# Moving the seam of attention and FFN, the weight lows and the opening of a two-layer block

### Which function is being tuned?

```python
# attention: LN with gain and bias, q k v projections, rope, causal softmax
x = (h - mu) * rsqrt(var + EPS) * ln_g + ln_b
q = rope((x @ wq.T + bq).reshape(b, s, 16, 128))
k = rope((x @ wk.T + bk).reshape(b, s, 16, 128))
v = (x @ wv.T + bv).reshape(b, s, 16, 128)
attn = softmax(where(causal, -inf, einsum('bihd,bjhd->bhij', q, k) / sqrt(128)))
o = einsum('bhij,bjhd->bihd', attn, v).reshape(b, s, 2048)
return o @ wo.T + bo + residual
# FFN: two 4-bit codes per byte, value = NVFP4_LUT[code] * scale of its block of 32
gate, up = xt @ Wg.T, xt @ Wu.T          # Wg, Wu: 2048 x 256
inter = gelu_tanh(gate) * up
out = inter @ Wd.T                       # Wd: 256 x 2048
# then linear attention and the table FFN (inner size 688)
```

### What was edited?

- Opening: the second product (w = 1) of units 0 and 1 goes to `o_bank`. The waits for gain and bias of the norm have a semaphore of their own; the first product waits for one half (128 features) of the input at a time; half of the other batch's statistics and its norm factors come later in VectorE's order.
- Weight lows: VectorE makes all 1024 columns of the 16 heads' pieces; GpSimd's part and ScalarE's rescaling stay only for the two pieces of the second layer.
- FP4: VectorE takes apart two pieces at a time as 32-bit words, and high and low are made for both nibbles in one instruction.
- Seam: the turned input of the FFN, its first weights and the gate and up products of its first tile are placed among the last attention steps on every engine.

Cut to its core:

```diff
-POOL_COLS = 3 * D
 RESIDUAL_STEPS = {9: 0, 12: 1}
 X0_NORM_AT = {0: (OTHER, "nrm"), 6: (FIRST, "xa"), 11: (OTHER, "xa")}
-BYTES_AT = (27, 28, 29, 31)
+BYTES_AT = (26, 27, 28, 29)
...
+UNPACK_AT = {1: 2, 3: 3, 5: 4, 8: 5}
...
-        w32 = [rr, rope]
-        bits = [prob[:, 0, i, :].bitcast(U8).rearrange("p (e n) -> p e n", n=Q_COLS) for i in range(NIBBLES)]
+        w32 = [rope, rr]
+        bits = [a.rearrange("p e n -> p (e n)").bitcast(U8).rearrange("p (e i n) -> p e i n", i=2, n=Q_COLS)
+                for a in (xa[:, 0:TPB, :], turned[:, 1, 0:2, :], prob[:, 0, 0:2, :], prob[:, 0, 2:4, :])]
+
+        def bits_of(pair):
+
+            return bits[pair if pair < 2 else 2 + pair % 2]
...
-            return min(j, HEADS), max(j - 1, 0)
+            return min(j, HEADS), max(j - HEADS, 0)
...
-            return (proj_bank, S_bank[0])[c] if (phase, b) == (1, 0) else side_bank[c]
+            return proj_bank if (phase, b) == (1, 0) else side_bank[c]
...
+        def qk_bank(u, w):
+
+            return o_bank if u < 2 and w else proj_bank
...
-                n = POOL_COLS if j < HEADS else W_COLS
-                pool.tensor_tensor(w_low(j)[:, 0:n], stage[:, j % 4, 0:n], w_high(j)[:, 0:n], ALU.subtract).then_inc(g_wl, 1)
+                pool.tensor_tensor(w_low(j), stage[:, j % 4, :], w_high(j), ALU.subtract).then_inc(g_wl, 1)
...
-                pool.wait_ge(d_bits, 2 * j + 2)
+                pool.wait_ge(d_bits, 2 * (j // 2) + 2)
                 if j >= 2:
-                    pool.wait_ge(d_fl, NIBBLES * (j - 1))
+                    pool.wait_ge(d_fl, j - 1)
                 for c in range(NIBBLES):
-                    code = bits[j % 2][:, c, :].bitcast(FP8)
+                    code = bits_of(j // 2)[:, c, j % 2, :].bitcast(FP8)
                     pool.tensor_tensor(w32[j % 2][:, c, :], code, scl[:, j % 4, :], ALU.mult).then_inc(g_w32, 1)
...
-                act.dma_start(dst[:, :], src).then_inc(s_small, 16)
+                act.dma_start(dst[:, :], src).then_inc(s_ln if dst in (ln_g, ln_b) else s_small, 16)
...
-                n = POOL_COLS if 0 < j < HEADS else W_COLS
-                for cols in (slice(0, n), slice(n, W_COLS))[:1 if n == W_COLS else 2]:
-                    last = act.activation(w_high(j)[:, cols], stage[:, j % 4, cols], ACT.Copy, scale=W_SCALE)
-                if j:
-                    last = act.activation(stage[:, j % 4, 0:n], stage[:, j % 4, 0:n], ACT.Copy, scale=W_SCALE)
+                last = act.activation(w_high(j), stage[:, j % 4, :], ACT.Copy, scale=W_SCALE)
+                if j >= HEADS:
+                    last = act.activation(stage[:, j % 4, :], stage[:, j % 4, :], ACT.Copy, scale=W_SCALE)
                 last.then_inc(a_wh, 1)
...
-                for c in range(NIBBLES):
-                    act.wait_ge(g_w32, NIBBLES * j + c + 1)
-                    act.activation(fh[w][:, c, cols], w32[j % 2][:, c, :], ACT.Copy, scale=W_SCALE * FP4_AS_FP8).then_inc(a_fh, 1)
+                act.wait_ge(g_w32, NIBBLES * (j + 1))
+                act.activation(fh[w][:, :, cols], w32[j % 2][:, :, :], ACT.Copy, scale=W_SCALE * FP4_AS_FP8).then_inc(a_fh, 1)
...
+                if s == UNITS + 1:
+                    gate_of(0, ACT.Gelu_apprx_tanh)
                 step(s)
                 if s in BYTES_AT:
                     to_bytes(BYTES_AT.index(s))
                     for e in range(2):
                         spread_entry(2 * BYTES_AT.index(s) + e)
-                if s == UNITS:
+                if s == UNITS - 1:
+                    high_xT(1, 0, (0,))
                     act.wait_ge(t_proj, 2 * UNITS)
                     high_fp4(0)
-                    high_xT(1, 0)
-            act.wait_ge(t_v, UNITS)
-            high_fp4(1)
+                if s == UNITS:
+                    high_xT(1, 0, (1,))
+                    act.wait_ge(t_v, UNITS)
+                    high_fp4(1)
...
-                cols = slice(POOL_COLS if j else 0, W_COLS)
                 dve.wait_ge(a_wh, j + 1)
-                dve.scalar_tensor_tensor(out=w_low(j)[:, cols], in0=stage[:, j % 4, cols], scalar=W_SCALE,
-                                         in1=w_high(j)[:, cols], op0=ALU.mult, op1=ALU.subtract).then_inc(d_wl, 1)
+                dve.scalar_tensor_tensor(out=w_low(j), in0=stage[:, j % 4, :], scalar=W_SCALE, in1=w_high(j),
+                                         op0=ALU.mult, op1=ALU.subtract).then_inc(d_wl, 1)
...
-            spread0(FIRST)
+            spread0(FIRST, range(TPB))
+            dve.wait_ge(s_ln, 16 * 2)
+            for v in (ln_g, ln_b):
+                dve.tensor_scalar(v[:, :], v[:, :], X_SCALE, None, ALU.mult).then_inc(d_vec, 1)
             first_norm()
             low_w(0)
-            dve.wait_ge(s_small, 16 * 5)
-            for v, scale in ((ln_g, X_SCALE), (ln_b, X_SCALE), (bias_v, P_SCALE), (bias_q, X_SCALE * W_SCALE),
-                             (bias_k, X_SCALE * W_SCALE)):
-                dve.tensor_scalar(v[:, :], v[:, :], scale, None, ALU.mult).then_inc(d_vec, 1)
-            dve.wait_ge(d_vec, 5)
+            dve.wait_ge(d_vec, 2)
             turned_x0(FIRST)
             low_xT0(FIRST)
-            spread0(OTHER)
+            dve.wait_ge(s_small, 16 * 3)
+            for v, scale in ((bias_v, P_SCALE), (bias_q, X_SCALE * W_SCALE), (bias_k, X_SCALE * W_SCALE)):
+                dve.tensor_scalar(v[:, :], v[:, :], scale, None, ALU.mult).then_inc(d_vec, 1)
+            spread0(OTHER, range(2))
             dve.wait_ge(s_rope, 16)
-
-            def unpacked(j):
-
-                r = byte[:, j % 4, :].bitcast(U16)
-                low, high, sign = (bits[j % 2][:, i, :].bitcast(U16) for i in range(3))
-                dve.wait_ge(a_byte, j + 1)
-                if j >= 2:
-                    dve.wait_ge(g_w32, NIBBLES * (j - 1))
-                dve.tensor_scalar(low, r, 2, 0x1C1C, ALU.logical_shift_left, ALU.bitwise_and)
-                dve.tensor_scalar(sign, r, 4, 0x8080, ALU.logical_shift_left, ALU.bitwise_and)
-                dve.tensor_scalar(high, r, 2, 0x1C1C, ALU.logical_shift_right, ALU.bitwise_and).then_inc(d_bits, 1)
-
-            def signed(j):
-
-                r = byte[:, j % 4, :].bitcast(U16)
-                low, high, sign = (bits[j % 2][:, i, :].bitcast(U16) for i in range(3))
-                dve.wait_ge(d_bits, 2 * j + 1)
+            dve.wait_ge(d_vec, 5)
...
+            def fields(pair):
+
+                r = byte[:, 2 * (pair % 2):2 * (pair % 2) + 2, :].rearrange("p i n -> p (i n)").bitcast(I32)
+                return [r] + [bits_of(pair)[:, e, :, :].rearrange("p i n -> p (i n)").bitcast(I32) for e in range(3)]
+
+            def unpacked(pair):
+
+                r, low, high, sign = fields(pair)
+                dve.wait_ge(a_byte, 2 * pair + 2)
+                if pair >= 2:
+                    dve.wait_ge(g_w32, 2 * NIBBLES * (pair - 1))
+                dve.tensor_scalar(low, r, 2, 0x1C1C1C1C, ALU.logical_shift_left, ALU.bitwise_and)
+                dve.tensor_scalar(sign, r, 4, -0x7F7F7F80, ALU.logical_shift_left, ALU.bitwise_and)
+                dve.tensor_scalar(high, r, 2, 0x1C1C1C1C, ALU.logical_shift_right, ALU.bitwise_and).then_inc(d_bits, 1)
...
-                    other_norms()
+                    spread0(OTHER, range(2, TPB))
                 if s - 1 in X0_TURN_AT:
                     low_xT0(OTHER, (X0_TURN_AT[s - 1],))
                 prepare(s)
+                if s == -2:
+                    other_norms()
...
-                if s == UNITS - 1:
-                    dve.wait_ge(t_pv, UNITS - 1)
+                if s == UNITS - 3:
                     unpacked(0)
                     signed(0)
+                if s == UNITS - 1:
+                    low_xT(1, 0, (0,))
+                    low_fp4(0)
                 if s == UNITS:
+                    low_xT(1, 0, (1,))
+                    dve.wait_ge(g_rot, 2 * UNITS)
                     unpacked(1)
                     signed(1)
-                    low_fp4(0)
-                    low_xT(1, 0)
-            low_fp4(1)
-            unpacked(2)
-            signed(2)
+                    low_fp4(1)
+            product_of(0)
...
-                if u or w:
+                if u == 1:
+                    pe.wait_ge(d_rope, 1 + w)
+                if u >= 2:
                     pe.wait_ge(d_rope, 2 * u + w)
                 if w == 1 and u - 2 in X0_TURN_AT:
                     pe.wait_ge(d_xT, KC + X0_TURN_AT[u - 2] + 1)
-                if u in (0, GROUP) and w == 0:
-                    pe.wait_ge(d_xTl, (place(b) + 1) * KC)
+                if u == GROUP and w == 0:
+                    pe.wait_ge(d_xTl, 2 * KC)
                 if is_new(u) and w == 0:
                     lows_done(h)
                 for c in range(KC):
                     ws = of_head(h, w, c)
                     xs = [a[:, c, b * S:(b + 1) * S] for a in (xTh, xTl)]
-                    last = product(proj_bank[:, :], ws, xs, c == 0, c == KC - 1)
```

(124 more changed lines are left out.)

1 line of the change is left out of this document (added).

### Where does the old version spend its time?

One profiled execution on the slowest core, in us unless ns is written; L12 is line 12 of the kernel. 1 busy time (PEld: TensorE's weight loads), 2 busy tenths in 40 slices (PEclk: granted clock), 3 DMA queues, 4 the chain that ended last, 5 costly groups with the idle time before them and its releaser, 6 DMA issues.

```text
span 617.0 us, 11526 instructions
## 1 busy us (share of the span) xinstructions
PE 539.3 (87%) x4178; PEld 363.9 (59%) x4186; DVE 493.5 (80%) x973; ACT 398.4 (65%) x885; POOL 400.5 (65%) x350
## 2 busy tenths in 40 slices
PE   6569899989899999999987788989999889987992
PEld 2246566656566666666655444545698667654771
DVE  6599999989899888899988989976746966767463
ACT  3497689778777797668887564646776456535230
POOL 1799889899998889888883568822223542434232
PEclk9899999999999999999998999999999998999997
DMA  7155444635454335664344234122010000000001
GB/s 282 35 116 120 108 92 119 101 72 133 74 129 82 69 66 82 170 97 70 68 79 97 93 104 127 44 69 66 16 36 1 1 2 1 1 1 1 1 7 63
DMA packets 98409, 44.64 MB, mean 72 GB/s; under 512 B 88240, under 2 KB 90672, under 8 KB 98352
## 3 DMA queue, kind: packets, MB, share of 16 engines
q1 hardware_dynamic: 97360, 43.35, 30.9%
q10 hardware_dynamic: 992, 0.55, 0.3%
HBM read 21.86 MB, written 1.05 MB: 37 GB/s over the span
## 4 chain that ended last, share of the span: by engine, by line
PE 44%; DVE 24%; POOL 13%; issue 9%; ACT 7%; DMA 2%; SPq 0%; ACTq 0%; POOLq 0%; DVEq 0%
PE bank L1503 39%; PE bank L1670 4%; DVE parts L1105 2%; POOL rr L527 2%; POOL qkl L556 2%; POOL rr L526 2%; DVE w_all_l L1234 2%; POOL qkl L534 2%; DVE nmax L1083 1%; DVE turned L1282 1%; DVE turned L1092 1%; ACT bank L724 1%; DMA bias_v<-in_bvT 1%; DVE vl L1113 1%; DVE ol L1119 1%
## 5 line engine op out<-in xcount | busy, mean ns | idle before, releaser
L1503 PE MATMUL bank<-xTh,w_all_h 128*128 128x512 f16 (+2 forms) x392 | 131.2, 335 | 9.5 <-DVE w_all_l L1039 4.3
L1503 PE MATMUL bank<-xTl,w_all_h 128*128 128x512 f16 (+2 forms) x392 | 131.0, 334 | 0.0
L1503 PE MATMUL bank<-xTh,w_all_l 128*128 128x512 f16 (+2 forms) x392 | 130.8, 334 | 0.0
L556 POOL TENSOR_TENSOR qkl<-turned,qkh 128x512 f16<-128x512 f32 (+1 forms) x44 | 54.0, 1228 | 107.9 <-ACT qkh L838 107.9
L724 ACT ACTIVATE bank<-bank,nmax 128x128 f32<-128x128 f32 (+3 forms) x128 | 64.2, 502 | 46.0 <-DVE nmax L1083 45.7
L526 POOL TENSOR_TENSOR rr<-turned 64x512 f32<-64x512 f32 x64 | 82.3, 1286 | 14.3 <-DVE turned L1094 8.7
L534 POOL TENSOR_TENSOR qkl<-rr,qkh 128x512 f16<-128x512 f32 x64 | 73.8, 1158 | 20.0 <-ACT qkh L743 17.5
L527 POOL TENSOR_TENSOR rr<-turned 64x512 f32<-64x512 f32 x64 | 81.4, 1273 | 3.7
L838 ACT ACTIVATE qkh<-turned 128x512 f16<-128x512 f32 (+1 forms) x44 | 27.6, 628 | 71.7 <-DVE turned L1282 68.0
L1105 DVE SCALAR_TENSOR_TENSOR parts<-bank,rscaled,parts 128x128 f16<-128x128 f32 (+3 forms) x128 | 65.2, 546 | 0.0
L1503 PEld LDWEIGHTS bank<-xTh,w_all_h 128*128 128x128 f16 (+1 forms) x392 | 38.5, 98 | 37.5 <-issue 12.4
(11 more groups left out here) (202 smaller groups left out, 1540.7 us busy)
## 6 DMA issues: line engine op xcount, KB each, us to landing
stage<-in_per_head SPq DMA_DIRECT2D x16, 512.0 KB, 4.0
xa<-in_codes SPq DMA_DIRECT2D x32, 128.0 KB, 2.8
stage<-in_packed SPq DMA_DIRECT2D x12, 256.0 KB, 2.8
stage<-in_scales SPq DMA_DIRECT2D x12, 256.0 KB, 3.3
pT<-parts SPq DMA_TRANSPOSE x128, 2.8
x<-in_x SPq DMA_DIRECT2D x2, 512.0 KB, 7.0
stage<-in_w1T SPq DMA_DIRECT2D x2, 512.0 KB, 4.0
rope<-in_ropes ACTq DMA_DIRECT2D x1, 512.0 KB, 9.5
```

The lines of the kernel that those rows point to most:

```text
L556: pool.tensor_tensor(il[n % 2][0:rows, :], inter[0:rows, n % 2, :], ih[n % 2][0:rows, :], ALU.subtract).then_inc(g_il, 1)
L1503: last = pe.matmul(dst, l, r, start=start and i == 0, stop=stop and i == 2, skip_group_check=skip)
```

### How long did it take before?

| | before |
|---|---|
| median of 3 runs | 622.41 us (619.25 to 622.46) |
| profiled execution | 618.84 us, span 617.0 us |
| busy, share of the span: PE, DVE, ACT, POOL | 87%, 80%, 65%, 65% |
| TensorE busy in 0 to 15, 15 to 25, 25 to 45 us | 9.24, 4.85, 13.41 us |
| TensorE busy in 100 to 200, 200 to 300, 300 to 380 us | 92.35, 94.69, 66.79 us |
| VectorE busy in the same three | 90.89, 89.29, 70.75 us |
| GpSimd busy in the same three | 91.47, 86.09, 53.77 us |
| ScalarE's rescaling of a staged piece | 17 times, median 854 ns |
| mean duration of a projection matmul, 128x512 | 0.33 us |

### What was expected?

Through attention it took TensorE and its hand-offs, in the opening over GpSimd, as the bound; gains of 1.4 + 0.6 + 4 + 2 + 4 + 1 = 13 us from 622.4 gave 609.4, say 610 us, range 602 to 617.

### Faster or slower?

Faster: a run takes 1.7% less time than it did.

The changed kernel takes 610.01 us, median of 4 runs (609.35 to 610.46); beside it the kernel before took 621.58 us (619.25 to 622.46). The ratio is 0.983 (95% interval 0.980 to 0.986). The profiled executions lie nearer: 618.84 us before, which is 2.7 us under its median, and 610.11 us after, with spans of 617.0 and 607.9 us.

What follows compares the result with a forecast made beforehand.

Steps and rivals of the forecast that it cites:

- The opening: Start of the kernel: second bank hides 1.4 us, shorter waits for vectors and input give 0.6 us.
- The shorter waits for vectors and input: Opening: waiting for two vectors rather than five, and one half of the input at a time, estimated at 0.6 us.
- The second bank: Opening: hides the rotation of the first head's product, 0.75 + 0.67 = 1.4 us, before the second product.
- The first steps: Three opening steps without GpSimd's weight-low of 1.62 us: up to 4.9 us, 4 counted since TensorE becomes the limit.
- The middle: Middle of attention: GpSimd loses 25 us of lows, ScalarE its rescaling; 2 us counted, TensorE being over 92% busy.
- That VectorE would pay no more than before: Heads' weight lows: four quarters at the short rate are 1.7 us, about the 1.62 us VectorE's quarter took.
- The way to 630 us: Slower case: a full low on VectorE lasts about 3 us beside GpSimd, 21 us more; chance of slower 0.06.
- The seam (the turn from attention to FFN) and the FP4 pairs: First tile's gate product fills TensorE's waits and weights are ready earlier, 4 us; FP4 pairs halve VectorE's instructions, 1 us.

### Why was the prediction right, and which of its terms were not?

The total was forecast at 610 us and measured at 610.0 us, 11.6 us under the kernel before. The direction and the kinds of gain held, but the sizes of the terms did not; they cancelled, so the exact hit is luck. The forecast added up 13 us of gains, and the traces show 10.5 us of them. In the order of the sum, read from marks (the end of one and the same instruction in the traces of both kernels: ScalarE's copy of v for each of the 32 attention units, its gelu for each FFN tile):

- **The opening was counted at 2.0 us and gave 2.7 us** by v of the first unit. The shorter waits for vectors and input were priced at 0.6 us; VectorE's first rotation product starts 1.5 us earlier (14.24 us, before 15.78). The second bank was priced at the 1.4 us of rotation that it hides. In a profiled execution with the second bank alone taken back, v came 3.9 us later from the second unit on: the rotation of k starts 1.95 us later, the next unit waits 1.5 us for its bank too, and TensorE ran at 0.50 of its clock from 20 to 25 us and 0.51 from 25 to 30 us, where the changed kernel has 0.69 and 1.00. That execution was the slowest of four (612.3 us; the others 609.8 to 610.4 us), so 3.9 us is no fixed price of the bank. A share of 0.50 is the lower of TensorE's two clock levels, 1.2 GHz, and 1.00 the higher, 2.4 GHz. In that execution the clock fell some 1 us after an idle time of TensorE of 2.1 us had ended and stayed low through an idle time of 4.0 us. The Trainium skill ("TensorE: Matmul & The Clock Gate", "What's actually happening") says that the throttled state is the default and that activity releases it; by that rule, the trace agrees.
- **The first steps were counted at 4 us and gave 1.7 us**, from the first unit to the sixth. This is the step that failed: it took GpSimd's part of a weight low off the chain at its full length of 1.62 us. What a piece gives back in the steady steps is 0.41 us. GpSimd's part began about 0.4 us before the rotation could have started anyway, and VectorE's whole low now holds GpSimd's first rotation instruction up: that took 2.18 us instead of 1.26 us. From one end of GpSimd's activation low (the low part of the rotated q and k) to the next a step with a weight low takes 9.21 us, against 9.62 us with the lows split again.
- **The middle was counted at 2 us and gave 4.1 us**, from the sixth unit to the twentieth. "TensorE is over 92% busy" was taken as a sign that little could be had. But the idle rest stood at one place, in front of the scores, and TensorE waited there for GpSimd in the steps with a low: 0.73 us with the split, 0.32 us now. The same 0.41 us per piece makes up both terms.
- **That VectorE would pay no more than before was right.** Its quarter took a median of 1.62 us and its whole takes 1.22 us. The way to 630 us, by which a full low would last about 3 us beside GpSimd (a length that the forecast worked out from no row; four quarters at the median would be 6.5 us), did not come about: one piece of 16 took 2.28 us, where it met a rotation already running, and the rest 1.21 to 1.43 us. In 11 of the 15 pieces of the changed kernel's steps the low starts some 0.16 us ahead of GpSimd's rotation and takes 1.21 or 1.22 us, and the rotation takes 2.17 or 2.18 us, where it takes 1.26 us by itself. The quarter of the kernel before took 0.41 us alone and, as a rule, 1.62 us behind GpSimd's part, ending about 0.3 us after it. The Trainium skill ("SBUF — State Buffer", "Who interferes with whom") states that a VectorE instruction with two SBUF inputs contends with a GpSimd instruction that reads SBUF, and that it is an exclusive lock; by that rule, these pieces agree. Two pieces differ: in one the low started 0.44 us behind the rotation and still took 1.22 us, while the rotation took 2.78 us, and in the other both took longer, 2.28 and 1.64 us. The first of them:

```profile
54.43 2.78 POOL L539 TENSOR_TENSOR rr<-turned 64x512 f32<-64x512 f32 x1 [1.01 <-DVE turned L1123]
54.87 1.22 DVE L1062 SCALAR_TENSOR_TENSOR w_all_l<-stage,w_all_h 128x1024 f16<-128x1024 f32 x1
```

- **The seam (the turn from attention to FFN) and the FP4 pairs were counted at 5 us and gave 2.0 us.** The first tile did fill waits: with it alone moved back behind attention, the trace was 2.9 us longer and the kernel took 614.4 us. (The 12 matmuls priced as its gate product are gate and up together.) What was not counted is what the earlier FP4 work costs in units 27 to 31, 1.5 us: the run with the tile moved back has this loss too, and the kernel before with the weight lows alone moved has not. Nor was it foreseen that TensorE's wait for GpSimd's activation lows in the FFN would hardly fall (7.9 to 7.5 us). What the pairs gave by themselves was not measured.
- **The rest** is no term of the forecast. In the tail the changed kernel's profiled execution loses 1.3 us on that of before, at a granted clock of 0.77 against 0.89, and the profiled execution of before lies 2.7 us under its median. So the marks sum to 10.5 us before the tail, and the medians differ by 11.6 us.

The main cause of the measured outcome is that the weight lows left GpSimd, since the way from VectorE's rotation product over GpSimd to the activation low paces the attention steps. From the third unit to the twentieth the change gained 5.4 us. With the weight lows alone split again between GpSimd and VectorE the trace lost these 5.4 us again (6.4 us in all by the end of attention, 1.6 of them in one set of scores at a lowered clock), and the kernel took 614.8 us. With the lows alone moved in the kernel before, 5.3 us were won in the same units.

That it is the way over GpSimd and not VectorE's or ScalarE's own time has a run for each. With the split kept and VectorE's quarter made first, VectorE's instruction fell from 1.62 to 0.41 us and the steps still grew, from 9.62 to 10.03 us, because GpSimd began its part 0.6 us later (0.2 us came back at the activation lows); that kernel took 623.6 us. By the end of attention its trace was 9.2 us behind that of the plain split, 5.4 us of them already from the opening. With ScalarE's old rescaling given back, the kernel took 610.7 us and the steps after the second unit kept their length.

What the opening is worth is less sure than the steps. With the lows alone moved in the kernel before, the kernel took 617.5 us, and its trace was 4.3 us behind by the second unit; 1.6 us of that stood before the first moved low, with a granted clock of 0.74 from 15 to 20 us against 1.00, and the moved low itself lengthened TensorE's wait by 0.8 us. Whether the moved lows need the new opening stays open.

### What carries over to other kernels?

When work leaves an engine, price what its chain gives back from the end of one hand-off to the end of the next, not the length of the instruction that goes: here 1.64 us left and 0.41 us came back per piece in the steady steps. A high busy share of the engine at the end says nothing of what the rest is worth; find where the rest stands and what ends there. And where two engines exclude each other, ask which of them paces before choosing which one starts first: the order that made VectorE's part four times shorter made each such step 0.41 us longer.

### What did the runs show of the hardware?

- The granted clock of TensorE in the same work differs from trace to trace, also far from the edit. In the same tail work it was 0.77 in the changed kernel, 0.89 before, and 1.00 with one bank and with ScalarE's work given back; the last two took back 2.5 us there of their 3.9 and 3.5 us. It differs between executions of one kernel too: with one bank the mean clock was 0.975 in the profiled execution (612.3 us) and 0.981 to 0.983 in the others (609.8 to 610.4 us). An effect of 2 to 4 us is read here from marks in the trace, beside the clock of the stretch, and not from the total.
- In the opening such a stretch looks like a cost of the edit. The scores of one unit took 3.44 us in place of 1.85 us with ScalarE's work given back, where the granted clock was 0.66 and not 1.00; before them the trace was 0.1 us late, behind the next unit's scores 3.3 us.
